# Five small tables looked up by matrix products instead of four, with table values split into bf16 pieces

**Profiler page.** One profiled execution on the slowest core, in us unless ns is written; L12 is line 12 of the kernel. 1 busy time (PEld: TensorE's weight loads), 2 busy tenths in 40 slices (PEclk: granted clock), 3 DMA queues, 4 the chain that ended last, 5 costly groups with the idle time before them and its releaser, 6 DMA issues.

```text
span 154.4 us, 3280 instructions
## 1 busy us (share of the span) xinstructions
PE 148.4 (96%) x1300; PEld 139.0 (90%) x1300; DVE 84.9 (55%) x195; ACT 80.7 (52%) x176; POOL 84.8 (55%) x95
## 2 busy tenths in 40 slices
PE   6979999998999999999999999999999999999984
PEld 5932589997999999999999999999999999999982
DVE  5995409989899999941194097109519510000020
ACT  7556387952268981344579104557900454890032
POOL 3777777777777777777777777777730000000000
DMA  4787610010001110001000100100100000000000
GB/s 95 189 317 249 172 16 13 15 17 15 13 13 13 17 15 17 13 15 15 17 13 13 17 13 13 13 17 13 15 15 0 0 4 0 0 4 2 0 0 1
DMA packets 6459, 5.39 MB, mean 35 GB/s; under 512 B 3494, under 2 KB 5914, under 8 KB 6316
## 3 DMA queue, kind: packets, MB, share of 16 engines
q1 hardware_dynamic: 3628, 3.74, 7.9%
q0 software_dynamic: 2816, 1.45, 6.1%
HBM read 5.18 MB, written 0.00 MB: 34 GB/s over the span
## 4 chain that ended last, share of the span: by engine, by line
PE 90%; SPq 3%; DMA 2%; ACT 2%; issue 1%; DVE 0%; ACTq 0%
PE ring_ps L920 32%; PE z_ps L950 26%; PE ring_ps L840 5%; PE h_ps L1007 4%; PE ring_ps L865 4%; PE h_ps L1021 4%; PE h_ps L853 3%; SPq L358 2%; DMA stack<-in_b_top_dram 2%; PE z_ps L853 2%; PE h_ps L897 2%; PE ring_ps L897 1%; PE ring_ps L1021 1%; PE h_ps L1030 1%; ACT feat L450 1%
## 5 line engine op out<-in xcount | busy, mean ns | idle before, releaser
L386 POOL DMA_INDIRECT rows_sb<-in_tbl_dram,ids_sb x88 | 84.0, 955 | 28.1 <-issue 26.5
L920 PE MATMUL ring_ps<-diag,feat 128*109 128x108 f32 x512 | 52.1, 260 | 0.7 <-issue 0.7
L920 PEld LDWEIGHTS ring_ps<-diag,feat 128*109 128x109 f32 x512 | 50.6, 176 | 1.6 <-issue 1.6
L694 DVE TENSOR_TENSOR feat<-fields_ps,feat 128x2912 f32<-128x2912 f32 (+2 forms) x12 | 25.7, 2173 | 0.2
L407 ACT COPY mom<-ring_ps 109x448 f32<-109x448 f32 x32 | 17.0, 532 | 15.2 <-PE ring_ps L920 14.7
L950 PE MATMUL z_ps<-mom,coef_x 91*128 91x128 f32 x208 | 23.9, 275 | 0.0
L950 PEld LDWEIGHTS z_ps<-mom,coef_x 91*128 91x128 f32 x208 | 23.5, 192 | 0.0
L656 DVE STREAM_TRANSPOSE fields_ps<-rows_sb 128x416 f32<-128x416 f32 (+2 forms) x12 | 4.7, 419 | 27.1 <-DMA rows_sb<-in_tbl_dram,ids_sb 17.1
L707 DVE TENSOR_TENSOR h_sb<-h_ps,dense_h 128x512 f32<-128x512 f32 (+1 forms) x5 | 2.9, 584 | 29.9 <-PE h_ps L1007 29.9
L408 ACT COPY mom<-ring_ps 64x416 f32<-64x416 f32 x32 | 15.9, 498 | 0.2
L431 ACT ACTIVATE z_sb<-z_ps,bias_z 128x128 f32<-128x128 f32 x7 | 2.2, 364 | 22.5 <-PE z_ps L950 22.5
(11 more groups left out here) (135 smaller groups left out, 163.5 us busy)
## 6 DMA issues: line engine op xcount, KB each, us to landing
feat<-in_L_rec_W_dram SPq DMA_DIRECT2D x1, 1664.0 KB, 7.3
rows_sb<-in_tbl_dram,ids_sb POOLq DMA_INDIRECT x88, 2.4
wt<-in_W_top_dram SPq DMA_DIRECT2D x2, 512.0 KB
diag<-in_tbl_dram SPq DMA_DIRECT2D x4, 112.0 KB
w_sb<-in_L_rec_W_dram SPq DMA_DIRECT2D x1, 338.0 KB, 3.0
diag<-in_tbl_dram SPq DMA_DIRECT2D x4, 13.0 KB
ids_sb<-in_ids_dram SPq DMA_DIRECT2D x1, 52.0 KB, 2.1
dense_in<-in_dense_ctx_dram SPq DMA_DIRECT2D x1, 32.0 KB
```

The source lines that it names most:

```text
L386: nc.gpsimd.indirect_dma_start(rows_sb[:, t, f * K:(f + 1) * K], None, tables[f], bass.IndirectOffsetOnAxis(ap=ids_sb[:, t, f:f + 1], axis ...
L694: nc.vector.tensor_tensor(dst, one.unsqueeze(2).to_broadcast([P, (g1 - g0) * CHUNK, ND, C]), two, ALU.mult).then_inc(s_pairs[c], g1 - g0)
L920: last = nc.tensor.matmul(into[0:ROWS, b, 0:COLS * QUADS], feat[:, t % 2, c, s, 0:ROWS], diag[:, t % 2, s].rearrange("p l q -> p (l q)"), ...
```

**Timings so far.**

| | before |
|---|---|
| time, median of three | 156.02 us (155.5 to 156.24) |
| time of the profiled execution | 156.22 us |
| its span | 154.4 us, 3280 instructions |
| TensorE matmul busy | 148.4 us (96%) |
| VectorE busy | 84.9 us (55%) |
| ScalarE busy | 80.7 us (52%) |
| GpSimd busy | 84.8 us (55%), 88 indirect DMAs |
| chain that ended last | PE 90%, SPq 3%, DMA 2%, ACT 2% |

**Computes.**

```
x1 = einsum('bik,bjk,hij->bhk', e, e, W1) + b1      # h = 128
x2 = einsum('bik,bjk,hij->bhk', x1, e, W2) + b2     # h = 128
z  = sum over k of concat([x1, x2])                 # 512 x 256
h  = relu(concat([z, dense_ctx]) @ W_top1 + b_top1) # 272 -> 512
h  = relu(h @ W_top2 + b_top2)                      # 512 -> 256
y  = h @ W_top3                                     # 512 x 1
```

**Patch.** A fifth table, of field 5 in the first clique, joins the hot fields, so that 84 rows are fetched by indirect DMA. The ids are no longer split before they are spread: one f16 value (id + 2.5) is spread for each hot field, ScalarE copies it from PSUM to SBUF as f16, and VectorE makes both `hot` (`match`) and the place in the group of four (`place`) from this copy by rounding in f32. The table in f32 is split in three bf16 pieces (`split`), so each `group_rows` is six bf16 matmuls instead of two f32 ones. The tables' working room moves from `diag` to `coef`. The order of the startup changes on VectorE, ScalarE and TensorE, and each table has a semaphore of its own. In tile 0, the first group of moments no longer waits for the turned `w1T` and `crossT`; the second does. The store of the second clique's fields comes after the first chunk of `diag`.

```diff
+    PIECES = 3
+    SHIFT = V / 2 + 0.5
+    ROUND = float(V * 2**23)
+    small = [f for f in range(FIELDS) if tables[f].shape[0] % (U * V) == 0 and tables[f].shape[0] <= P * U * V]
+    HOT = [f for f in small if f >= C][:4] + [f for f in small if f < C][-1:]
...
-                for p0, p1 in ((0, TP // 16 * 16), (TP // 16 * 16, TP)):
-                    for j, f in enumerate(HOT):
-                        rows = tables[f].rearrange("(p w) k -> p (w k)", p=TP)
-                        sp.dma_start(tab[p0:p1, j, :], rows[p0:p1]).then_inc(s_tab, 16)
+                for j, f in enumerate(HOT):
+                    rows = tables[f].rearrange("(p w) k -> p (w k)", p=TP)
+                    for p0, p1 in ((0, TP // 16 * 16), (TP // 16 * 16, TP)):
+                        sp.dma_start(tab[p0:p1, j, :], rows[p0:p1]).then_inc(s_tab[j], 16)
...
             for j in range(NH):
-                act.wait_ge(s_lo_pe, j + 1)
-                nc.scalar.copy(low[:, j, :], early_ps[j][:, :]).then_inc(s_low, 1)
+                act.wait_ge(s_index_pe, j + 1)
+                nc.scalar.copy(index[:, j, :], index_ps[j][:, :]).then_inc(s_index, 1)
...
-            for j in range(NH):
-                dve.wait_ge(s_hi_pe, j + 1)
+            def match(j):
+                dve.wait_ge(s_index, j + 1)
                 for u in range(U):
-                    last = nc.vector.tensor_scalar(hot[0:TP, j, u], ring[j][0:TP, :], row_f[0:TP, u:u + 1], None,
-                                                   ALU.is_equal)
+                    last = nc.vector.tensor_scalar(hot[0:TP, j, u], index[0:TP, j], ROUND, row_f[0:TP, u:u + 1],
+                                                   ALU.add, ALU.is_equal)
                 last.then_inc(s_hot, 1)
+            def split(j):
+                dve.wait_ge(s_tab[j], 32)
+                nc.vector.tensor_tensor(rest[0:TP, j], tab[0:TP, j], pieces[0][0:TP, j], ALU.subtract).then_inc(s_piece, 1)
+                dve.wait_ge(s_piece, 2 * j + 1)
+                nc.vector.tensor_tensor(pieces[2][0:TP, j], rest[0:TP, j], pieces[1][0:TP, j],
+                                        ALU.subtract).then_inc(s_piece, 1)
+            def place(j):
+                nc.vector.tensor_scalar(low[:, j], index[:, j], ROUND, ROUND, ALU.add, ALU.subtract).then_inc(s_low, 1)
+                dve.wait_ge(s_low, 2 * j + 1)
+                nc.vector.tensor_tensor(low[:, j], index[:, j], low[:, j], ALU.subtract).then_inc(s_low, 1)
...
+            for j in range(2):
+                match(j)
+                split(j)
+            place(0)
+            match(2)
+            place(1)
             choose(0)
+            split(2)
+            match(3)
+            choose(1)
+            split(3)
+            place(2)
+            match(4)
+            split(4)
+            place(3)
+            place(4)
+            choose(2)
...
-            choose(1)
+            choose(3)
...
+            choose(4)
...
-            choose(2)
...
-            choose(3)
...
                 for u in range(U):
-                    last = nc.tensor.matmul(ring[j][:, :], tab[0:TP, j, u * P:(u + 1) * P], hot[0:TP, j, u, :],
-                                            start=(u == 0), stop=(u == U - 1))
+                    for x in range(PIECES):
+                        last = nc.tensor.matmul(ring[j % 4][:, :], pieces[x][0:TP, j, u * P:(u + 1) * P], hot[0:TP, j, u, :],
+                                                start=(u == 0 and x == 0), stop=(u == U - 1 and x == PIECES - 1))
...
                     if t == 0 and n == 0:
+                        pe.wait_ge(s_own, len(own_banks))
+                    if t == 0 and n == 1:
                         turned(pe, FIRST)
-                        pe.wait_ge(s_own, len(own_banks))
...
             group_rows(0)
-            dense_turned()
             group_rows(1)
             pick_rows(0)
-            dense_products()
+            dense_turned()
             group_rows(2)
             pick_rows(1)
+            dense_products()
             group_rows(3)
             pick_rows(2)
             turn_w2(0)
+            pick_rows(3)
+            group_rows(4)
             turn_w2(1)
-            pick_rows(3)
-            for n in range(2, BANKS_W2T):
+            turn_w2(2)
+            pick_rows(4)
+            for n in range(3, BANKS_W2T):
                 turn_w2(n)
```

More of the change, by code:

```diff
@@ L55, in dlrm_cin_tower @@
     U, V = 2, QUADS
-    HOT = [f for f in range(C, FIELDS) if tables[f].shape[0] % (U * V) == 0 and tables[f].shape[0] <= P * U * V][:4]
+    PIECES = 3
[3 more added lines that the diff above has]
+    HOT = [f for f in small if f >= C][:4] + [f for f in small if f < C][-1:]
     TP = tables[HOT[0]].shape[0] // (U * V)
@@ L67, in dlrm_cin_tower @@
     GOT = [sum(b - a for a, b in RUNS[c]) for c in range(2)]
-    assert len(HOT) == 4 and all(tables[f].shape[0] == TP * U * V for f in HOT)
+    assert len(HOT) == 5 and all(tables[f].shape[0] == TP * U * V for f in HOT)
     assert (P, K, H1, H2) == (128, 32, 128, 128) and FIELDS == 2 * C and C % 2 == 1 and ROWS <= P
@@ L108, in dlrm_cin_tower @@
         NT = NH * U * P
-        hot = mom[:, 0:NH * U * BATCH].rearrange("p (j u s) -> p j u s", j=NH, u=U)
-        low = mom.bitcast(BF16)[:, 2 * NH * U * BATCH:NH * (2 * U + 1) * BATCH].rearrange("p (j s) -> p j s", j=NH)
-        room = diag[:, 1].rearrange("p b l q -> p (b l q)")
+        room = coef[:, :, :].rearrange("p l r -> p (l r)")
+        mom16 = mom.bitcast(BF16)
+        hot = mom16[:, 0:NT * TILES].rearrange("p (j u s) -> p j u s", j=NH, u=U)
+        at = NT * TILES
+        low = mom.bitcast(F16)[:, at:at + NH * BATCH].rearrange("p (j s) -> p j s", j=NH)
+        at += NH * BATCH
+        last_piece = room.bitcast(BF16)[:, 2 * (2 * NT + 2 * BATCH):2 * (2 * NT + 2 * BATCH) + NT]
+        last_piece = last_piece.rearrange("p (j w) -> p j w", j=NH)
+        index = mom.bitcast(F16)[:, at:at + NH * BATCH].rearrange("p (j s) -> p j s", j=NH)
         tab = room[:, 0:NT].rearrange("p (j w) -> p j w", j=NH)
-        chosen = room[:, NT:NT + 2 * BATCH].rearrange("p (n s) -> p n s", n=2)
+        rest = room[:, NT:2 * NT].rearrange("p (j w) -> p j w", j=NH)
+        chosen = room[:, 2 * NT:2 * NT + 2 * BATCH].rearrange("p (n s) -> p n s", n=2)
+        upper = lambda ap: ap.bitcast(BF16)[:, :, 1::2]
+        pieces = [upper(tab), upper(rest), last_piece]
         picked = sb("picked", [P, NH, TILES, BL])
-        ids_i = sb("ids_i", [P, 2, TILES, FIELDS], I32)
-        ids_h = sb("ids_h", [P, 2, TILES, FIELDS], F16)
+        ids_h = sb("ids_h", [P, NH, TILES], F16)
         row_i = sb("row_i", [P, U], I32)
@@ L179, in dlrm_cin_tower @@
         s_row = sem("s_row")
-        s_tab = sem("s_tab")
-        s_split = sem("s_split")
+        s_tab = [sem(f"s_tab{j}") for j in range(NH)]
+        s_piece = sem("s_piece")
         s_pick_c = sem("s_pick_c")
-        s_hi_pe = sem("s_hi_pe")
-        s_lo_pe = sem("s_lo_pe")
+        s_index_pe = sem("s_index_pe")
+        s_index = sem("s_index")
         s_hot = sem("s_hot")
@@ L340, in dlrm_cin_tower @@
         early_ps = [z_ps, fields_ps, *h_ps]
+        index_ps = [*ring, fields_ps]
         turn_ps = ring[2:4] + [*h_ps, z_ps, h_ps[0]] + [h_ps[1], h_ps[0], *ring[0:2]] + [*ring[2:4], *h_ps, ring[0]]
@@ L379, in _ @@
                                     pattern=[[-1, P]], channel_multiplier=1).then_inc(s_zero, 1)
-            nc.gpsimd.iota(row_i[:, :], [[1, U]], base=0, channel_multiplier=U).then_inc(s_row, 1)
+            nc.gpsimd.iota(row_i[:, :], [[V, U]], base=V, channel_multiplier=U * V).then_inc(s_row, 1)
             pool.wait_ge(s_ids, 16)
@@ L443, in copy_picked @@
                 act.wait_ge(s_picked_pe, j + 1)
-                nc.scalar.copy(picked[:, j].rearrange("p t b -> p (t b)"), ring[j][:, 0:P]).then_inc(s_picked, 1)
+                nc.scalar.copy(picked[:, j].rearrange("p t b -> p (t b)"), ring[j % 4][:, 0:P]).then_inc(s_picked, 1)
             def copy_w2T(n):
@@ L503, in _ @@
             copy_w2T(0)
+            copy_picked(3)
             copy_w2T(1)
-            copy_picked(3)
-            for n in range(2, BANKS_W2T):
+            copy_w2T(2)
+            copy_picked(4)
+            for n in range(3, BANKS_W2T):
                 copy_w2T(n)
@@ L563, in _ @@
             for q in range(QUADS):
-                last = nc.vector.memset(vals[q * K:(q + 1) * K, :], float(q))
+                last = nc.vector.memset(vals[q * K:(q + 1) * K, :], q + SHIFT - V)
             last.then_inc(s_mask, 1)
@@ L570, in _ @@
             dve.wait_ge(s_row, 1)
-            nc.vector.tensor_copy(row_f[:, :], row_i[:, :]).then_inc(s_pick_c, 1)
+            nc.vector.tensor_scalar(row_f[:, :], row_i[:, :], ROUND, None, ALU.add).then_inc(s_pick_c, 1)
             dve.wait_ge(s_ids, 16)
-            flat = ids_sb[:, :, :].bitcast(I32)
-            nc.vector.tensor_scalar(ids_i[:, 0], flat, 2, None, ALU.logical_shift_right).then_inc(s_split, 1)
```

(65 more changed lines are left out.)

**After the run.** Run time went up by 1.7%.

The changed kernel takes 158.57 us in the median of four executions, against 155.94 us before: 1.0171 of it, with a 95% interval of 1.0092 to 1.0249. It is slower, outside the predicted range of 154.3 to 157.3 us. The four times stand in two pairs: 157.74 and 157.76 us, with a mean granted clock of 1.00, and 159.38 and 159.40 us, with 0.989. Both pairs lie above the range, and the median between them is a time that no execution took. The profiled execution is one of the second pair (159.38 us, span 157.6 us).

What follows compares the result with a forecast made beforehand. The prediction took TensorE to run almost without a gap from 22.1 us to the end, so the start of `own` and the gap before the first moments counted: 156.0 + 0.1 - 0.6 = 155.5 us, range 154.3 to 157.3 us.

Steps and rivals of the forecast that it cites:

- The sum that failed: Startup, up to the start of `own`: 0.8 + 0.7 - 1.4, so `own` starts 0.1 us later, give or take one.
- 1.4 us of TensorE work saved: Startup behind 9.97 us: three f32 lookups of about 5.7 us become bf16 ones of 3.9, plus a 0.36 us pick.
- TensorE would stand 0.7 us, at the fourth pick alone: Startup: the fourth pick waits for its `choose` behind the W1 sums, about 0.7 us of TensorE idle.
- about a third of 742 ns: VectorE in the startup: each match from SBUF takes about a third of the 742 ns it took from PSUM.
- VectorE's work just fits in front of 22 us: Startup: ten matches, ten split operations, ten place operations and a fifth `choose` on VectorE just fit ahead of 22 us.
- Two more table loads would push the dense part back by 0.8 us: Startup: two loads at about 0.41 us each delay the dense load and W2 by 0.8 us.
- Each bf16 lookup takes 1.3 us: TensorE in the startup: 1.3 us per bf16 lookup, where four f32 lookups cost 7.9 us.
- The gain behind the startup: Ahead of the first moments: TensorE's 0.72 us wait for the `crossT` copy goes, of which 0.4 to 0.7 us stay gained.
- VectorE's 0.4 us of slack: After the first moments: VectorE's products are only some 0.4 us ahead of TensorE, which limits the gain there.
- the four saved fetches lie off the path: Indirect fetches: saving four gives nothing, since GpSimd's rows arrive ahead of their use.
- The way to a slower end: Startup: f16 VectorE operations near 742 ns hold back last pick and `own` by 3 us, 158.6 us; slower by over 0.5%: 0.27.

**Why the prediction was wrong.**

**The main cause.** In each lookup VectorE keeps one row of four (`choose`), and TensorE's pick waits for this. The new lookups lengthened VectorE's chain of work in front of the picks, TensorE stood and waited for it, and the making of the coefficients (`own`), behind which everything follows without a gap, began at 25.39 us instead of 22.10. VectorE spent 14.6 us on the lookups instead of 8.4. With its place operations left out (3.6 us), and everything else of the change kept, five tables too, the kernel took 155.7 us instead of 158.57; with its split operations left out instead (4.2 us), 155.91 us. The kernel before took 156.09 us beside them.

**The sum that failed.** The prediction let `own` start 0.1 us later, out of 0.8 us for delayed loads, 0.7 us of idle TensorE, and 1.4 us of TensorE work saved. The traces give, from 9 us to the start of `own`: 1.0 us of idle time before and 3.5 after, which is 2.5 more; work of 12.09 us before and 12.90 after, of which 1.65 are the lower clock (with idle products put in TensorE's waits, the clock stayed full and `own` began 1.65 us earlier), so 0.84 less work. 2.5 - 0.84 + 1.65 = 3.3 us, the whole shift. Against the forecast that is 1.0 us more idle time (2.5 where 0.8 + 0.7 was given), 0.6 us less work saved, and 1.65 us of clock. Term by term:

- *TensorE would stand 0.7 us, at the fourth pick alone.* This is the step that failed. It stood 1.02, 1.62 and 0.84 us at the first, third and fourth pick, each time for VectorE's `choose`. Of VectorE's operations the prediction priced only the matches, about a third of 742 ns, or 0.25 us; they took 0.31. Splits and places it counted but gave no price (they took 0.30 to 0.43 us each), and the sum in order of the program was never written down: between 8 and 18 us there was no room, 7.79 us of 10 to 18 us were busy, and the third `choose` began at 16.11 us.
- *VectorE's work just fits in front of 22 us.* The total nearly did, since its last small copies in front of `own` ended at 23.6 us, and at 22.4 us where the clock stayed full. What counts is when each `choose` comes, as TensorE takes the picks in a fixed order between the turns of W2: a late third pick holds back all seven turns.
- *Two more table loads would push the dense part back by 0.8 us.* It began at 10.47 us instead of 9.97, behind a pick that had itself waited 1.02 us for VectorE. At that point the load was not the last wait. Without the place operations it was: TensorE then stood 1.03 us for the dense part, which began at 10.47 us too. With the splits left out it waited for the load until 10.07 us, and with idle products in the waits until 10.91, so the loads alone cost 0.1 to 0.9 us by execution, and the 0.8 us lie within that. The load of W2, pushed back by the same two loads, held up nothing here; with the splits left out TensorE waited 1.3 us for it.
- *Each bf16 lookup takes 1.3 us.* It took 1.47 in the timeline (1.39 from the start of the six products to that of the next ones) where f32 took 1.9 to 2.1; the saving was real, 0.84 us net of the fifth pick and lookup where 1.4 was forecast.
- *Nothing was said of the clock.* TensorE was busy for only 6.25 us of 10 to 18 us and for 0.17 us of 18 to 19 us; then its granted clock fell, to 0.50, that is 1.2 GHz, from 20.0 to 22.5 us, and the fifth lookup took 2.66 us instead of 1.47. With 13 idle products put in the waits, all five executions took 157.73 to 157.82 us at full clock; without them, two of four took 159.4 us at a mean clock of 0.989. So the clock is 1.6 us of the loss in such executions, and the other 1.7 us, in all of them, are what the waits for VectorE cost beyond what the change saves. The Trainium skill, page "TensorE: Matmul & The Clock Gate", section "What's actually happening", says that an activity monitor sets the clock by how busy TensorE has been lately; the trace and the run with the idle products agree with it.

**The gain behind the startup.** The prediction gave 0.4 to 0.7 us for no longer waiting for the copy of `crossT` ahead of the first moments. Those edits alone, made to the kernel before, gave 0.4 us (0.2 to 0.6), the low end of it. In the changed kernel the gap of 0.72 us was gone, but 0.32 us came back at VectorE's sums, and the span still ended 129.7 us after VectorE's first large product, against 129.9 before. In the kernel with four tables, where VectorE waited for rows, the end kept its distance from VectorE's product and not from `own`. So VectorE sets the pace between `own` and the first moments, as far as that one trace shows. The prediction had taken VectorE's 0.4 us of slack as the least that the edits would give; they gave 0.4 us by the times and 0.2 by the traces.

**Fetches.** That the four saved fetches lie off the path held for this kernel, as everything in front of the features was late. It would not hold for a quick one: with only four tables looked up the new way, the kernel took 154.78 us (0.992 of before), and VectorE there waited 2.72 us for fetched rows of the first clique, until 21.51 us, when `own` had begun at 20.05 us. So the new startup is a gain with four tables: `own` began 2.05 us earlier than before, and VectorE's first large product 1.35 us earlier (23.12 against 24.47 us). The whole gain of 1.3 us holds the edits at the moments too, which gave 0.4 us alone; what the lookup and the new order of the startup gave each was not separated. The fifth table turns the gain into a loss: it adds 2.9 us to VectorE's chain, a fifth of the 14.6, when that chain is already full.

**The way to a slower end.** The prediction named 158.6 us, if f16 operations on VectorE ran at nearly the 742 ns of the matches from PSUM. The condition did not hold: they took 296 to 425 ns. That the median is 158.57 us is luck, as it lies between pairs of 157.75 and 159.39 us; the number of operations made the first pair, and the clock the second. The same 425 ns for a `tensor_tensor` of 512 f16 elements as for one of 256 f32 elements (428 and 425 ns) is what the Trainium skill's page "VectorE: DVE Perf Modes", section "The perf-mode tier table", leads one to expect: its table gives `tensor_tensor` twice the rate for bf16 in SBUF that it gives for fp32. This trace agrees, with f16 in place of bf16.

**What to carry to other kernels.**

When a change moves work from one engine to another in a startup where they hand over to each other, list the receiving engine's operations in program order with their durations, and read off when each hand-over comes; a total that fits does not show it. Ask of each part alone whether it pays: here the changed kernel with four tables was 1.3 us faster than the one before, and the fifth table, added at the same time, lost more than that. Short waits of TensorE can cost twice, once by themselves and once by the clock afterwards, and a few idle products in the waits show how much is the clock.

**What the runs showed of the hardware.**

- TensorE's clock fell to half although its longest single wait was 1.62 us: in the 8 us from 10 to 18 us it stood 1.75 us in all, and another 0.84 us shortly after. It did so in two of four executions of one kernel, while filling the waits with products kept 1.00 in five of five. With four tables, where two picks waited 1.6 us in all, it stayed at 1.00 in all four.
- One `tensor_scalar` of 512 f16 elements from SBUF took 296 ns with two constants, and 346 ns with a scalar per partition, which is 0.31 us for each of a pair; a compare with a scalar per partition that read f32 from PSUM and wrote f32 took 742 ns.
